# The first layer's experts in three rounded products, with a step of slack at each hand-over

**Trace summary.** How to read it: one execution, slowest core, us unless ns; L and a number is a source line. 1 busy time by engine, 2 the same in 40 slices (tenths; PEclk the granted TensorE clock), 3 DMA queues, 4 the chain that set the end, 5 groups by cost and what they waited for, 6 DMA issues and landing times. The chain is left out here.

```text
span 2863.0 us, 44741 instructions
## 1 busy us (share of the span) xinstructions
PE 2408.0 (84%) x14174; PEld 1519.7 (53%) x14199; DVE 1523.2 (53%) x3328; ACT 1204.7 (42%) x2488; POOL 781.2 (27%) x1051
## 2 busy tenths in 40 slices
PE   7999999999788899903889999999999444999980
PEld 4676567656665477703453343333433343888870
DVE  4544354445443133365678989899880451222227
ACT  3334333432231112222347878888788221222222
POOL 2333233323326033313340011020110463222222
PEclk9999999999978999956898999999999557999995
DMA  3000000000033022232731313223100521111115
GB/s 125 1 0 0 0 0 0 0 0 0 8 123 102 16 89 88 88 127 84 142 118 24 46 24 46 30 40 46 24 2 1 220 87 60 52 51 51 51 42 176
DMA packets 94226, 156.54 MB, mean 55 GB/s; under 512 B 16664, under 2 KB 65656, under 8 KB 93688
## 3 DMA queue, kind: packets, MB, share of 16 engines
q1 hardware_dynamic: 81048, 119.23, 16.4%
q0 software_dynamic: 13056, 35.73, 3.3%
HBM read 97.96 MB, written 63.27 MB: 56 GB/s over the span
## 5 line engine op out<-in xcount | busy, mean ns | idle before, releaser
L2318 DVE TENSOR_REDUCE at_M<-at_MRING 128x1 f32<-128x512 f32 x1024 | 637.1, 684 | 109.5 <-PE at_MRING L2528 106.4
L2435 ACT ACTIVATE at_PB<-at_RING 128x512 f32<-128x512 f32 x1024 | 555.0, 597 | 106.4 <-PE at_RING L2540 80.3
L2556 PE MATMUL at_PO<-at_PB,at_VS 128*17 128x256 f32 x4096 | 324.7, 389 | 10.9 <-ACT at_OS L2442 10.9
L2540 PE MATMUL at_RING<-at_QS,at_KS 49*128 49x512 f32 x1024 | 278.5, 503 | 6.6 <-DMA at_QS<-shift_rows 6.5
L2528 PE MATMUL at_MRING<-at_KS,at_QS 48*128 48x512 f32 x1024 | 229.7, 416 | 21.5 <-DMA at_KS<-qk_rows 19.1
L2540 PEld LDWEIGHTS at_RING<-at_QS,at_KS 49*128 49x128 f32 x1024 | 111.6, 185 | 209.0 <-ACT at_PB L2435 165.7
L1680 DVE CAST ex_XTH<-ex_PX 128x256 fp32r<-128x256 f32 x75 | 31.8, 425 | 277.8 <-PE ex_PUP L1726 263.4
L2250 POOL TENSOR_TENSOR at_FU<-at_FU,at_BO 128x256 f32<-128x256 f32 x32 | 23.0, 731 | 550.6 <-ACT at_FU L2420 550.6
L2556 PEld LDWEIGHTS at_PO<-at_PB,at_VS 128*17 128x17 f32 x4096 | 69.1, 95 | 195.2 <-ACT at_PB L2435 146.0
L1747 PE MATMUL ex_PY<-moe_WD,ex_HT 128*128 x576 | 136.2, 379 | 0.0
L2528 PEld LDWEIGHTS at_MRING<-at_KS,at_QS 48*128 48x128 f32 x1024 | 109.1, 191 | 44.4 <-DMA at_KS<-qk_rows 19.5
(11 more groups left out here) (306 smaller groups left out, 4827.9 us busy)
## 6 DMA issues: line engine op xcount, KB each, us to landing
ex_XG<-routed_rows SPq DMA_DIRECT2D x156, 128.5 KB, 2.1
cb_GY<-expert_rows SPq DMA_DIRECT2D x32, 512.0 KB, 5.2
at_QS<-qk_rows SPq DMA_DIRECT2D x96, 128.0 KB, 4.6
at_KS<-qk_rows SPq DMA_DIRECT2D x96, 128.0 KB, 7.4
qk_rows<-at_HI SPq DMA_DIRECT2D x16, 512.0 KB, 3.7
qk_rows<-at_LO SPq DMA_DIRECT2D x16, 512.0 KB, 4.5
moe_WU<-in_up SPq DMA_DIRECT2D x8, 1024.0 KB
routed_rows<-in_spare SPq DMA_DIRECT2D x2, 2056.0 KB, 14.4
```

The source lines that it names most:

```text
L2318: V.tensor_reduce(M2[q % 2][:, e, pair, qt, half:half + 1], MRING[u % NM][:, :], AX.X, ALU.max).then_inc(m_read, 1)
L2435: A.activation(PB[(2 * p + e) % PBUF][:, :], take("S", p, e)[:, :], ACT.Exp, scale=SCALE).then_inc(ring_read, 1)
L2540: T.matmul(put("S", p, e)[:, :], KS[rows, 2 * quad + pair, kt * P:(kt + 1) * P], QS[rows, 2 * quad + pair, g * GROUP:(g + 1) * GROUP], sta ...
L2556: ins = T.matmul(PO[32 * j:32 * j + VW, cols], VS[b][:, kt, head * VW:(head + 1) * VW], PB[(4 * step + j) % PBUF][:, cols], start=(kt == 0 ...
```

**Timings so far.**

- median of three runs: 2854.14 us (2848.45 to 2866.42)
- profiled execution: 2864.97 us, span 2863.0 us
- PE busy: 2408.0 us, 84% of the span
- DVE busy: 1523.2 us, 53%
- ACT busy: 1204.7 us, 42%
- first layer's expert stage: about 1001 to 1219 us of the span
- mean granted TensorE clock: 0.91

**Task.**

```python
# 8 experts, hidden size H = 176, C = 256 features, 4096 tokens, each sent to its top 2
y, g = split(xf @ shared_gw.T)            # shared expert, hidden size 352
shared = silu(g) * y @ shared_dw.T
scores = sigmoid(xf @ gate_w.T)
_, topk_idx = top_k(scores + gate_bias, 2)
w = normalized scores of the two picks
for e in range(8):
    g_e, u_e = split(xf @ up_w[e].T)      # 256 -> 2 x 176
    h = silu(g_e) * u_e
    out += h @ down_w[e].T * we[:, None]  # 176 -> 256
return shared + out
```

**Change tried.** The expert stage of the first layer is replaced. Every float32 operand is held as a rounded high part (type F32R) and a rounded remainder, and a product becomes high x high + high x low + low x high, summed in PSUM. Gate and up are one product of 2 x 176 = 352 columns. PX and PH get a second buffer. TensorE's step is reordered so that each piece of work belongs to a later tile than its consumer in the same step: transpose tile t+3, project t+2, transpose the hidden rows of t+1, multiply down t. The expert number of a tile is read once, ahead of the down product, and the loop holds 24 tiles, for three rounds. The evacuation of PY moves from VectorE to ScalarE.

The weights are split in the routing stage, in 16 units spread over groups 5 and 6 of the shared expert; the high parts lie over tiles of the routing stage that have been read by then (XN, HTA), the low parts over the weights themselves.

```diff
+        def split_units(g, m):
+            n = 3 if m < NS - 1 else 2
+            at = (g - SPLIT_AT) * EXPERTS + 3 * m
+            return range(at, at + n) if SPLIT_AT <= g < SPLIT_AT + 2 else ()
...
+                    for u in split_units(g, m):       # VectorE, after each gated product
+                        v.wait_ge(split_high, u + 1)
+                        raw, high, low = part(u)
+                        V.tensor_tensor(low, raw, high.bitcast(F32), ALU.subtract
+                                        ).then_inc(split_low, 1)
...
+                    for u in split_units(g, m):       # ScalarE, after each silu
+                        if u == 0:
+                            for n in range(SETS):
+                                a.wait_ge(scattered[n], 16 * ST * TOPK)
+                            a.wait_ge(w_load, 32 * EXPERTS)
+                            a.wait_ge(hid_full, SPLIT_AT * NS)
+                        raw, high, low = part(u)
+                        A.activation(high, raw, ACT.Copy).then_inc(split_high, 1)
...
+            with a.Fori(0, ROUNDS) as i:              # ScalarE, expert stage
+                for n in range(AHEAD):
+                    t = i * AHEAD + n
+                    silu(t + 2, n % 2)
+                    high(t + 1, 1 - n % 2)
+                    rows_out(i, n)
...
+            with v.Fori(0, ROUNDS) as i:              # VectorE, expert stage
+                for n in range(AHEAD):
+                    t = i * AHEAD + n
+                    turned(t + 3, 1 - n % 2)
+                    hidden(t + 2, n % 2)
+                    low(t + 1, 1 - n % 2)
...
+            def project(t, m, e):                     # TensorE, expert stage
+                pe.wait_ge(xt_read, t + 1)
+                if not isinstance(t, int) or t >= 2:
+                    pe.wait_ge(hh_ready, t - 1)
+                for k in range(KD):
+                    for x, w in ((XTH, WUH), (XTH, WUL), (XTL, WUH)):
+                        ins = T.matmul(PGU[m][:, 0:2 * hid], x[m][:, k, :], w[:, e, k, :],
+                                       start=(k == 0 and w is WUH and x is XTH),
+                                       stop=(k == KD - 1 and x is XTL))
+                ins.then_inc(gu_full, 1)
...
+            def down(t, m, e):
+                pe.wait_ge(ht_read, t + 1)
+                pe.wait_ge(y_read, t - 1 if m else t)
+                for c in range(HC):
+                    for h, w in ((HTH, WDH), (HTH, WDL), (HTL, WDH)):
+                        ins = T.matmul(PY[m][:, 0:D], h[m][0:HP, c, :], w[0:HP, e, c, :],
+                                       start=(c == 0 and w is WDH and h is HTH),
+                                       stop=(c == HC - 1 and h is HTL))
+                ins.then_inc(y_full, 1)
...
+            with pe.Fori(0, ROUNDS // 3) as i:
+                e = {n: expert(i * 3 * AHEAD + n) for n in range(3)}
+                for n in range(3 * AHEAD):
+                    t = i * 3 * AHEAD + n
+                    turn(t + 3, 1 - n % 2, (n + 3) % AHEAD, i * 3 + 1 + (n + 3) // AHEAD)
+                    project(t + 2, n % 2, e[n + 2])
+                    turn_hidden(t + 1, 1 - n % 2)
+                    if n < 3 * AHEAD - 1:
+                        e[n + 3] = expert(t + 3)
+                    down(t, n % 2, e[n])
```

More of the change, by code:

```diff
@@ L845 @@
 SGR = GROUPS // SETS
+SPLIT_AT = 5
 def route_stage(nc, X, XN, HTA, WT, EXP_OF, ROW_OF, SHARED, w_router, gate_bias, w_sgate,
@@ L940, in route_stage, with part @@
         SPLIT_ORDER = (1, 2, 3, 0, 4, 5, 6, 7)
+        def split_units(g, m):
+            n = 3 if m < NS - 1 else 2
+            at = (g - SPLIT_AT) * EXPERTS + 3 * m
+            return range(at, at + n) if SPLIT_AT <= g < SPLIT_AT + 2 else ()
+        def part(u):
+            WU, WUH, WUL, WD, WDH, WDL, HP = parts
+            e = u % EXPERTS
+            if u < EXPERTS:
+                return WU[:, e, :, :], WUH[:, e, :, :], WUL[:, e, :, :]
+            return WD[0:HP, e, :, :], WDH[0:HP, e, :, :], WDL[0:HP, e, :, :]
         plan = []
@@ L1207, in _ @@
                     gated(g)
-            if parts:
+            if hs:
+                v.wait_ge(split_low, 2 * EXPERTS)
+            else:
                 raw, high, low = parts
@@ L1272, in _ @@
             a.wait_ge(xn_ready, TILES)
-            if parts:
+            if not hs:
                 raw, high, low = parts
@@ L1370, in _, with split_expert_stage @@
                     share(g)
-def expert_stage(nc, EXP_OF, ROW_OF, WU, WD, w_load, xs, ys, ident_d, hid):
+def split_expert_stage(nc, EXP_OF, ROW_OF, WUH, WUL, WDH, WDL, xs, ys, ident_d, hid):
     with ExitStack() as ctx:
@@ L1381, in expert_stage @@
         XG = [sb(f"XG{n}", [P, ROW]) for n in range(AHEAD)]
-        XT = [sb(f"XT{n}", [P, KD, P]) for n in range(2)]
+        XTH = [sb(f"XTH{n}", [P, KD, P], F32R) for n in range(2)]
+        XTL = [sb(f"XTL{n}", [P, KD, P], F32R) for n in range(2)]
         SG = [sb(f"SG{n}", [P, hid]) for n in range(2)]
         HH = [sb(f"HH{n}", [P, hid]) for n in range(2)]
-        HT = [sb(f"HT{n}", [P, HC, P]) for n in range(2)]
+        HTH = [sb(f"HTH{n}", [P, HC, P], F32R) for n in range(2)]
+        HTL = [sb(f"HTL{n}", [P, HC, P], F32R) for n in range(2)]
         YO = [sb(f"YO{n}", [P, D]) for n in range(AHEAD)]
         PAUSE = sb("PAUSE", [P, 1])
[L1388 to L1391, removed]
+        PX = [pb(f"PX{n}", [P, GROUP]) for n in range(2)]
+        PGU = [pb(f"PGU{n}", [P, GROUP]) for n in range(2)]
+        PH = [pb(f"PH{n}", [P, GROUP]) for n in range(2)]
         PY = [pb(f"PY{n}", [P, GROUP]) for n in range(2)]
@@ L1395, in expert_stage @@
         xt_full = sem("xt_full")
+        xt_high = sem("xt_high")
         xt_read = sem("xt_read")
-        gate_full = sem("gate_full")
-        up_full = sem("up_full")
+        gu_full = sem("gu_full")
         sg_ready = sem("sg_ready")
@@ L1401, in expert_stage @@
         ht_full = sem("ht_full")
+        ht_high = sem("ht_high")
         ht_read = sem("ht_read")
@@ L1448, in _, with high, rows_out @@
         def _(a):
+            A = nc.scalar
             def silu(t, m):
-                a.wait_ge(gate_full, t + 1)
-                nc.scalar.activation(SG[m][:, :], PGA[m][:, 0:hid], ACT.Silu
-                                     ).then_inc(sg_ready, 1)
+                a.wait_ge(gu_full, t + 1)
+                if not isinstance(t, int) or t >= 2:
+                    a.wait_ge(hh_ready, t - 1)
+                A.activation(SG[m][:, :], PGU[m][:, 0:hid], ACT.Silu).then_inc(sg_ready, 1)
+            def high(t, m):
+                a.wait_ge(ht_full, t + 1)
+                if not isinstance(t, int) or t >= 2:
+                    a.wait_ge(y_full, t - 1)
+                A.activation(HTH[m][0:HP, :, :].rearrange("p c t -> p (c t)"),
+                             PH[m][0:HP, 0:HC * P], ACT.Copy).then_inc(ht_high, 1)
+            def rows_out(i, n):
+                t = i * AHEAD + n
+                a.wait_ge(y_full, t + 1)
+                a.wait_ge(stored[n], i * 16)
+                A.activation(YO[n][:, :], PY[n % 2][:, 0:D], ACT.Copy).then_inc(y_read, 1)
             silu(0, 0)
+            silu(1, 1)
+            high(0, 0)
             with a.Fori(0, ROUNDS) as i:
@@ L1456, in _, with low @@
                     t = i * AHEAD + n
[L1458 to L1462, removed]
+                    silu(t + 2, n % 2)
+                    high(t + 1, 1 - n % 2)
+                    rows_out(i, n)
         @block.vector
         def _(v):
+            V = nc.vector
             def turned(t, m):
                 v.wait_ge(xt_full, t + 1)
-                nc.vector.tensor_copy(XT[m][:, :, :].rearrange("p k t -> p (k t)"), PX[:, 0:D]
-                                      ).then_inc(xt_read, 1)
+                if not isinstance(t, int) or t >= 2:
+                    v.wait_ge(gu_full, t - 1)
+                px = PX[m][:, 0:D]
+                hi = XTH[m][:, :, :].rearrange("p k t -> p (k t)")
+                V.tensor_copy(hi, px).then_inc(xt_high, 1)
+                v.wait_ge(xt_high, t + 1)
+                V.tensor_tensor(XTL[m][:, :, :].rearrange("p k t -> p (k t)"), px,
+                                hi.bitcast(F32), ALU.subtract).then_inc(xt_read, 1)
             def hidden(t, m):
                 v.wait_ge(sg_ready, t + 1)
-                v.wait_ge(up_full, t + 1)
-                nc.vector.tensor_tensor(HH[m][:, :], SG[m][:, :], PUP[m][:, 0:hid], ALU.mult
-                                        ).then_inc(hh_ready, 1)
+                if not isinstance(t, int) or t >= 2:
+                    v.wait_ge(ht_full, t - 1)
+                V.tensor_tensor(HH[m][:, :], SG[m][:, :], PGU[m][:, hid:2 * hid], ALU.mult
+                                ).then_inc(hh_ready, 1)
+            def low(t, m):
+                v.wait_ge(ht_high, t + 1)
+                V.tensor_tensor(HTL[m][0:HP, :, :].rearrange("p c t -> p (c t)"),
```

(67 more changed lines are left out.)

**Effect.** Run time went down by 1.0%.

The kernel after takes 2828.22 us (median of four runs, 2819.68 to 2832.61) against 2858.25 us before, measured beside it: a ratio of 0.9895, with a 95% interval from 0.9859 to 0.9931. The forecast was 2803 us, some 52 us less than the kernel before; 30 us came.

What follows compares the result with a forecast made beforehand. PE was taken to bound the first layer's expert stage: 72 tiles at 2.2 us (158 us) plus some 5 us for rounds, against 218, saves 55 us; less 3 us for the weights' split, 52 us, giving 2803 us, range 2784 to 2829.

Steps and rivals of the forecast that it cites:

- Step that failed: First layer's expert stage: the load of the expert number can hide behind queued matmuls, within 2.2 us allowed per tile.
- PE as the bound: First layer's expert stage before the change: PE busy 201.36 of 218 us, so PE sets its pace.
- Price of a rounded matmul: New expert tile: 0.16 us for 352 columns, 0.115 us for 256; with transposes 2.07 us of PE in all.
- The rival that rounded matmuls would be no faster for each column: Expert stage: three parts cost 1.5 times float32, 1 us more per step, about 2925 us; slower by over 1%: 0.03.
- Other engines: Expert stage: VectorE about 1.6 us per tile and ScalarE 1.1 us, both under PE.
- Loop starts: Expert stage's loop: some 5 us for three rounds instead of nine.
- Split of the weights: Routing stage: 16 roundings, roughly 11 us on ScalarE and a little more on VectorE, between gates; 3 us charged.
- Milder miss: Expert stage: a row load or the number's load paces the step at 2.6 us, leaving 2830 us; no separate chance given.

**Why the direction was right and the size was not.**

The main cause: with the three rounded parts the matmuls of a tile need 2.12 us, against 2.49 us for float32 products in the same order, but the step (the work of one tile) stayed at 2.40 us, because TensorE's instruction sequencer, whose serial work holds the read of the expert number, needs longer than the matmuls. With the reads left out of the steps (three numbers used again for all tiles of a round) the step fell to 2.12 us, the expert stage from 185.5 to 163.7 us and the kernel from 2828.22 to 2801.36 us. That is the missing gain.

The measured 2828.22 us lies within the stated range of 2784 to 2829 us, but only 0.8 us under its upper end, and by another path than the one forecast: the gain was to come from shorter matmuls, and nearly all of it came from the other parts of the change. That the time fell within the range is in part luck.

- *Step that failed.* The prediction said that the number's load "can hide behind queued matmuls". Next to the shorter matmuls it doesn't. With one read in a step, at its head, the step took 2.21 us, with a second one 2.95 us: 0.74 us for a read, about what three reads in a row at the start of a loop round take each (0.8 us). By these numbers the sequencer has about 2.21 - 0.74 = 1.47 us of other work in a step, an estimate; with one read it comes to 2.2 us, over the matmuls' 2.12 us. With the read ahead of the down product, where the change put it, the step took 0.19 us more, 2.40 us. The slower load there (344 ns at the median instead of 302) explains part of that; the rest is open. The page "Perfetto Trace Analysis" of the Trainium skill, section "Sequencer-only Instruction (DRAIN, etc)", says that a sequencer is ready for its next instruction only after such an instruction has executed and its update is pushed, and that the profile shows the execution alone. The trace agrees for the read: of the 0.8 us from one to the next at the round's start, the load takes 0.30 to 0.31 us and the register operations and the bound check behind it about 0.2 us, and the rest stands in no record.
- *PE as the bound.* The prediction took PE's 201 us busy of 218 us for the bound of the stage before. But with the same float32 products in the new order and loop the stage took 189.5 instead of 218.9 us, with PE busy in 185.31 of 187 us. So what the change brought beside the three rounded parts gave nearly all of the measured gain: 29.4 us of the stage's 33.4, and in the kernel's time the rounded parts made no difference that could be told (2826.37 us without them, 2828.22 us with them). The waits view of the kernel before has what could be gained: PGA's weight loads waited for issue 72 times, 44.7 us in all, right behind the read of the number. In all 72 steps the sequencer went on to the down product 0.04 us after ScalarE had copied the hidden rows that it needs, and read the next number only behind that; with float32 products in the new order these rows were ready 1.35 us (median) ahead. That this brought the read out of the way is read from the traces, not tested by a run. With the read at the head of the step the rounded parts did give something: the stage took 177.1 us, 12.4 us less than with float32 products. The page "Perfetto Trace Analysis" of the Trainium skill says at its head that matmul busy time is a bad metric for how close a kernel is to roofline, "because matmuls are pipelined". The trace agrees: after the change PE was busy in 172.02 of 181 us, and 21.8 us of the stage could still go.
- *Price of a rounded matmul.* Estimated by columns at 0.16 us for 352 and 0.115 us for 256; measured 0.16 and 0.12 us. The sum of 2.07 us for a tile's matmuls came to 2.12 us. The rival that rounded matmuls would be no faster for each column fell with that.
- *Other engines.* 1.6 us per tile on VectorE and 1.1 us on ScalarE were stated without a row. Measured, 112.72 and 70.97 us over 72 tiles are 1.57 and 0.99 us, both under PE's step.
- *Loop starts.* About 5 us were allowed. The two later starts took two long steps each, 4.04 + 3.84 and 4.02 + 3.03 us, or 5.3 us above four regular steps of 2.40 us. The sum was right, by another price: a start costs over 2 us instead of 1.15 us. It reads three numbers, 0.8 us each, and the matmuls queued ahead of them run out: at the second round the last of them starts at 1062.51 us and the next matmul at 1064.55. With a loop of 8 tiles in nine rounds instead of 24 in three the stage grew by 12.5 us. Of the 5.3 us, 1.4 are in one step that ran at a lower clock (below).
- *Split of the weights.* 3 us were charged, none appeared: PE's busy time in the two stretches with the split is 13.60 us of 15, before and after.
- *Milder miss.* The prediction named a number's load that paces the step at 2.6 us and leaves 2830 us. It is what happened, at a mean step of 2.48 us; it was only given too little weight, and its 2830 us lay just outside the range.

The sum, put right: the stage went from 218.9 to 185.5 us instead of to 163 us, and without the reads it was 163.7 us.

**What to carry to other kernels.**

When a step's matmuls get shorter and more numerous, count the sequencer's own serial work beside them, above all a register read from memory, 0.74 us for each one added here. A stall that the waits view puts down to "issue" and to no engine is the sign of it. Look for it in the kernel before the change: it was there, 44.7 us in 72 waits, while PE's busy time of 201 us in 218 hid it. Time the parts of a change that ease hand-overs and those that make products cheaper in separate kernels first: here the kernel with the first part alone, float32 products in the new order, was as fast as the one with both.

**What was not expected of the hardware.**

The duration of a register read differs from kernel to kernel: 297 to 737 ns with a median of 344 ns ahead of the down product, 302 ns at the median at the head of the step. The place alone doesn't set it: with float32 products the read stood ahead of the down product as well, and took 303 ns at the median, at most 492; with two reads in a step, one at each place, both were short, 302 ns at the median and at most 497 ns. The cause was not found.

At the start of the second round PE waited 1.77 us for the reads, and the step after it ran at a lower granted clock: 0.54 from 1064.60 to 1068.30 us, most of it at the lower level of 1.2 GHz, with matmuls 0.29 us apart instead of 0.16. The timeline and the windows view of the kernel after:

```profile
1064.55 0.43 PE L1560 MATMUL ex_PX<-ex_IDENT,ex_XG 128*128 128x128 f32 x2 [1.77 <-issue]
...
1065.34 0.49 PE L1574 MATMUL ex_PGU<-moe_WU,ex_XTH 128*128 x1
1065.63 0.49 PE L1574 MATMUL ex_PGU<-moe_XN,ex_XTL 128*128 x1
```

```profile
1064.60:1068.30 3.70, 3.70 (x16) 3.43 (x17) 1.59 (x4) 0.70 (x2) 0.40 (x1) 0.54 0.28 71
```

That step took 3.84 us. A wait like this is not followed by a lower clock each time: at the start of the third round of the same kernel the step behind the wait ran at 1.00 (1124.50 to 1127.50 us) and took 3.03 us. In the kernel with nine rounds, four of the eight later starts were followed by a step at 0.54 to 0.70 (3.4 to 3.9 us) and four by one at 1.00 (2.8 to 3.1 us). What decides between the two was not found.

The four steps behind the slow one took 2.11 to 2.16 us, since the sequencer had run ahead while the matmuls were slow: at the first of them the read of the number starts 0.2 us before the step's first PX (1068.16 against 1068.39 us), and the lead is used up by the fifth, where it starts 0.7 us behind it (1077.61 against 1076.90).
